# GpSimd blanks the slots of the gathered rows one at a time, each just ahead of its own gather

### Which function is being tuned?

```python
# x: 4096 x 128 float32, adj: 4096 x 4096 int32, an entry is 1 with probability 1/256
def L0(x, adj):                      # in chunks of 128 rows
    mask = adj_chunk != 0
    masked = where(mask[:, :, None], x[None, :, :], neg)
    m = max(masked, axis=1)          # 128 x 128
    return where(any(mask, axis=1)[:, None], m, 0)

x = layernorm(x + L0(x, adj))
x = layernorm(x + L1(x, W, a, adj))  # attention: softmax over neighbours, elu
```

### What was edited?

The two memsets for a group, of 20 and of 10 slots, become 30 memsets of one slot (128 partitions x 128 float32). The memset of a slot is put behind the gather of the slot before it, and each gather waits on a semaphore for the memset of its own slot. The gathers, their order and their number stay.

```diff
--- before.py
+++ after.py
@@ -685,48 +685,52 @@
                 load_second(k)
 
 
-            def blank_direct(g):
-                if g:
+
+            SLOT_AT = [k * GT + t for t in range(GT) for k in range(DIRECT)] + [DIRECT * GT + k for k in range(EXTRA)]
+
+            def blank(g, n):
+                if g and n == 0:
                     pool.wait_ge(direct_read, g)
-                pool.memset(G[:, 0:DIRECT * GT, :], ABSENT).then_inc(blanked, 1)
-
-            def blank_extra(g):
-                if g:
+                if g and n == DIRECT * GT:
                     pool.wait_ge(extra_ready, g)
-                pool.memset(G[:, DIRECT * GT:DIRECT * GT + EXTRA, :], ABSENT).then_inc(blanked, 1)
-
-            def gather_direct(g, tiles):
-                pool.wait_ge(list_ready, g + 1)
-                pool.wait_ge(blanked, 2 * g + 1)
-                for t in tiles:
-                    for k in range(DIRECT):
-                        pool.indirect_dma_start(
-                            out=G[:, k * GT + t, :], out_offset=None, in_=x,
-                            in_offset=bass.IndirectOffsetOnAxis(ap=idx[:, t, k:k + 1], axis=0),
-                            bounds_check=N - 1, oob_is_err=False).then_inc(gathered, 16)
-
-            def gather_extra(g, ks):
-                wait_taken(pool, "index", g + 1)
-                pool.wait_ge(blanked, 2 * g + 2)
-                for k in ks:
+                pool.memset(G[:, SLOT_AT[n], :], ABSENT).then_inc(blanked, 1)
+
+            def gather(g, n):
+                pool.wait_ge(blanked, g * len(SLOT_AT) + n + 1)
+                if n < DIRECT * GT:
+                    t, k = n // DIRECT, n % DIRECT
+                    if n == 0:
+                        pool.wait_ge(list_ready, g + 1)
                     pool.indirect_dma_start(
-                        out=G[:, DIRECT * GT + k, :], out_offset=None, in_=x,
+                        out=G[:, SLOT_AT[n], :], out_offset=None, in_=x,
+                        in_offset=bass.IndirectOffsetOnAxis(ap=idx[:, t, k:k + 1], axis=0),
+                        bounds_check=N - 1, oob_is_err=False).then_inc(gathered, 16)
+                else:
+                    k = n - DIRECT * GT
+                    if k == 0:
+                        wait_taken(pool, "index", g + 1)
+                    pool.indirect_dma_start(
+                        out=G[:, SLOT_AT[n], :], out_offset=None, in_=x,
                         in_offset=bass.IndirectOffsetOnAxis(ap=idx_extra[:, k:k + 1], axis=0),
                         bounds_check=N - 1, oob_is_err=False).then_inc(extra_gathered, 16)
+                if n + 1 < len(SLOT_AT):
+                    blank(g, n + 1)
 
             for g in range(GROUPS + 1):
                 load_adj(g + 1, 0)
                 load_adj(g + 1, 1)
                 if g:
-                    blank_direct(g - 1)
-                    gather_direct(g - 1, (0, 1))
+                    blank(g - 1, 0)
+                    for n in range(DIRECT * GT // 2):
+                        gather(g - 1, n)
                 load_adj(g + 1, 2)
                 if g:
-                    gather_direct(g - 1, (2, 3))
-                    blank_extra(g - 1)
+                    for n in range(DIRECT * GT // 2, DIRECT * GT):
+                        gather(g - 1, n)
                 load_adj(g + 1, 3)
                 if g:
-                    gather_extra(g - 1, range(EXTRA))
+                    for n in range(DIRECT * GT, len(SLOT_AT)):
+                        gather(g - 1, n)
 
 
             pool.wait_ge(ex_listed, 1)
```

### What does the profiler show before the change?

How to read it: one execution, slowest core, us unless ns; L and a number is a source line. 1 busy time by engine, 2 the same in 40 slices (tenths; PEclk the granted TensorE clock), 3 DMA queues, 4 the chain that set the end, 5 groups by cost and what they waited for, 6 DMA issues and landing times.

```text
span 757.0 us, 17269 instructions
## 1 busy us (share of the span) xinstructions
PE 658.7 (87%) x6605; PEld 503.6 (67%) x6675; DVE 601.8 (80%) x1320; ACT 580.4 (77%) x853; POOL 342.9 (45%) x310
## 2 busy tenths in 40 slices
PE   2999999899898998988988598999988989799752
PEld 1556665465555564655654297998977989799741
DVE  5556857988879789878886799986659999989582
ACT  5998888578587587776877878796579999898271
POOL 4100277678676786786776855884000000000030
PEclk9999999999999999999999799999999999999857
DMA  9997656775876786758741522431312323221030
GB/s 174 205 222 152 132 114 130 151 172 101 179 152 130 161 176 136 165 133 154 169 112 54 161 66 74 111 89 43 113 56 64 91 77 92 77 91 43 15 60 17
DMA packets 60512, 87.37 MB, mean 115 GB/s; under 512 B 7714, under 2 KB 33326, under 8 KB 60428
## 3 DMA queue, kind: packets, MB, share of 16 engines
q0 software_dynamic: 27328, 42.14, 32.0%
q1 hardware_dynamic: 33100, 44.10, 18.7%
HBM read 108.12 MB, written 21.04 MB: 171 GB/s over the span
## 4 chain that ended last, share of the span: by engine, by line
DVE 26%; PE 24%; issue 17%; POOL 16%; ACT 13%; DMA 2%; POOLq 0%; DVEq 0%; ACTq 0%
POOL G L703 13%; PE psS L1052 8%; DVE acc L1453 5%; PE psR L1242 4%; DVE x_split L1700 3%; ACT x_split L869 3%; DVE level_head L1489 3%; ACT adj_in L869 3%; PE psA L1023 3%; PE psR L1033 2%; DMA G<-in_x_dram,idx 2%; ACT at_home L781 2%; DVE adj_in L1700 2%; ACT hot L788 2%; PE psR L1327 1%
## 5 line engine op out<-in xcount | busy, mean ns | idle before, releaser
L703 POOL DMA_INDIRECT G<-in_x_dram,idx x160 | 184.6, 1154 | 91.0 <-issue 46.3
L1052 PE MATMUL psS<-hot,x_split 128*128 128x512 bf16 x698 | 198.8, 389 | 20.6 <-DVE acc L1453 12.9
L1453 DVE TENSOR_TENSOR acc<-acc,psS 128x1024 f32<-128x1024 f32 x120 | 145.8, 1215 | 56.4 <-PE psS L1052 56.2
L788 ACT ACTIVATE hot<-psR,is_none 128x512 bf16<-128x512 f32 x256 | 167.4, 701 | 17.1 <-PE psR L1033 15.5
L781 ACT ACTIVATE at_home<-psA 128x1024 fp8e4<-128x1024 bf16 x128 | 133.1, 1040 | 60.5 <-PE psA L1023 60.4
L1052 PEld LDWEIGHTS psS<-hot,x_split 128*128 128x128 bf16 x768 | 73.3, 98 | 83.3 <-DVE acc L1453 18.1
L1067 PEld LDWEIGHTS psC<-taken_book,hot 128*128 128x128 bf16 x1024 | 61.3, 97 | 61.5 <-issue 10.3
L712 POOL DMA_INDIRECT G<-in_x_dram,idx_extra x80 | 90.5, 1132 | 25.5 <-issue 23.8
L1033 PE MATMUL psR<-at_home,first 128*128 128x512 fp8e4 x256 | 99.0, 388 | 3.4 <-ACT hot L788 3.3
L734 POOL DMA_INDIRECT adj_in<-in_adj_dram,exact_idx x4 | 5.1, 1284 | 201.9 <-DVE exact_idx L1987 201.0
L1023 PE MATMUL psA<-ident_bf,adj_in 128*128 128x128 bf16 x1024 | 80.7, 223 | 13.8 <-DVE taken_book L1428 10.4
(11 more groups left out here) (317 smaller groups left out, 1208.3 us busy)
## 6 DMA issues: line engine op xcount, KB each, us to landing
adj_in<-in_adj_dram POOLq DMA_DIRECT2D x28, 1024.0 KB
adjT_dram<-at_home SPq DMA_DIRECT2D x32, 512.0 KB, 3.1
at_home<-adjT_dram SPq DMA_DIRECT2D x32, 384.0 KB, 3.9
adj_in<-in_adj_dram POOLq DMA_DIRECT2D x8, 512.0 KB, 8.3
at_home<-adjT_dram SPq DMA_DIRECT2D x16, 256.0 KB, 2.8
G<-in_x_dram,idx POOLq DMA_INDIRECT x160
own<-in_x_dram SPq DMA_DIRECT2D x8, 256.0 KB
x_dram<-x1w SPq DMA_DIRECT2D x8, 256.0 KB, 3.8
```

The source lines that it names most:

```text
L703: pool.indirect_dma_start(out=G[:, k * GT + t, :], out_offset=None, in_=x, in_offset=bass.IndirectOffsetOnAxis(ap=idx[:, t, k:k + 1], axis=0),
L788: nc.scalar.activation(hot[:, n % 4, :], psR[:, n % 2, :], ACT.Relu, bias=is_none[:, :]).then_inc(hot_ready, 1)
L1052: mm = nc.tensor.matmul(psS[:, b, s % 2 * ROWS:(s % 2 + 1) * ROWS], x_split[:, k, s, :], hot[:, n % 4, :], start=(k == 0), stop=(k == 2))
L1453: V.tensor_tensor(acc_flat, acc_flat, psS[:, b, :], ALU.max).then_inc(free[b], 1)
```

### How fast was the old version?

| | us |
|---|---|
| time, median of 3 runs (lowest to highest) | 756.25 (754.84 to 761.13) |
| the profiled execution, its own time | 758.85 |
| its span in the profile | 757.0 |
| busy: PE, DVE, ACT, POOL | 658.7, 601.8, 580.4, 342.9 |
| the 160 direct gathers (L703), busy | 184.6 |
| the 80 extra gathers (L712), busy | 90.5 |
| share of L703 in the chain that ended last | 13% of the span |
| start of the first direct gather of groups 0 to 7 | 91.89, 142.72, 194.46, 246.06, 298.50, 350.23, 400.50, 460.78 |
| end of the last extra gather of group 7 | 521.17 |

### What happened to the run time?

Run time went up by 12.9%.

The kernel with the change takes 854.75 us (852.17 to 857.08, 10 runs) where the kernel before takes 757.02 us (751.93 to 761.83, 10 runs): a ratio of 1.129, with a 95% interval of 1.126 to 1.132. The profiled execution's span is 853.4 us where it was 757.0.

The account below looks back on a forecast made before the run. The prediction took the first layer to be bound by the loop of direct gathers and VectorE's list. Six turns 94 us, group 7's delay 6 and its series 22, less a few, made 110 more: 866 us, range 805 to 890.

Parts of the forecast that it names:

- hand-over: GpSimd, before each gather: one waiting for a memset right ahead starts 0.85 us after its end, against 0.30 us behind another gather.
- The pitch of the gathers: GpSimd's gathers: from one start to the next, 1.30 us becomes about 2.08, 0.78 us more for a gather.
- The memset itself: GpSimd's memset of one slot, 128 columns: estimated at about 0.23 us from 2.28 us for 2560 columns and 1.18 for 1280.
- A closed loop that counts every lengthening: First layer, direct gathers to VectorE's next list: a turn takes 51.74 us, and a longer gather series lengthens it by as much.
- some slack: GpSimd's extra gathers: 7.8 us longer less 1.18, which uses up the slack of 4.43 and 2.28 us.
- The removal of the large memset gains nothing: GpSimd's 2.28 us memset lies ahead of its wait for the list, still 4.43 us, so removing it gains nothing.
- The size of a turn: Loop of groups 0 to 5: twenty direct gathers add 15.6 us to each turn, 94 us in six turns.
- The last groups: Groups 6 and 7: group 6 delays group 7 by about 6 us; group 7's two series on the chain add some 22.
- a few us: Whole kernel: taken off the added time for gathers now slowed by other things, leaving 110 us more; no exact size given.
- The rival, that the small memset vanishes in the 0.30 us ahead of a gather: Before each gather: pitch stays 1.30 us, time about 755 us; no own chance, but faster 0.02, same 0.03.

### Why was the prediction right in its range and wrong in some of its steps?

**The main cause.** The change costs 98 us (757.02 to 854.75) because each gather has to wait for a memset that GpSimd issued right before it: from the end of that memset to the start of the gather 0.79 us pass. The prediction named this hand-over as the dear part. When the same 240 memsets were issued two gathers ahead, so that each had long ended when its gather came, the gap was 0.17 us and the kernel took 749.86 us, 105 us less than the changed kernel and 1.1% less than the kernel before. What the small memsets cost by their work, their number or contention stands in those 749.86 us too, so it is not the cause of the loss.

The 98 us also hide a gain. The changed kernel no longer has the memset of 20 slots, and the kernel before, with that memset cut to one slot (19 slots of a group left unblanked), took 735.50 us instead of 759.84. Counted from there, the small memsets cost some 14 us (735.50 to 749.86) and the hand-over 105 (749.86 to 854.75).

The Trainium skill, in "Perfetto Trace Analysis", section "Summary: the profiler window per engine type", lists the propagation of a semaphore among what the profile leaves out, for five of its six kinds of instruction; of GpSimd's own it says only that most things can be left out. The trace agrees in so far as the 0.79 us stand in no instruction's busy time, but as idle time ahead of the gather, 177.7 us in all; what they consist of no run shows.

**The pitch of the gathers: right, 3% off.** The prediction had 2.08 us for a gather in place of 1.30; it is 2.01. A gather that waited for a memset of 1.19 us had stood 0.85 us behind it; behind one of 0.22 us it is 0.79. The memset itself was estimated at 0.23 us, where a straight line through the two figures that the prediction names gives 0.2, and takes 0.22.

**A closed loop that counts every lengthening: right for the direct gathers, though another loop bound in the end.** The prediction's loop runs through VectorE's list: 20 direct gathers land, VectorE reduces them and writes the next list, and that releases the next 20. In the mean of six turns a turn grew from 51.4 to 63.7 us (308.6 / 6 and 382.1 / 6), and VectorE's idle time ahead of the reduction from 18.9 to 115.5 us in all. With the single-slot blanks for the 20 direct gathers alone the loss was 74.1 us, of the 94.9 that the change costs against the same runs of the kernel before, and for the 10 extra ones alone 16.0 us: in the kernel before those stood beside the loop with some slack, as the prediction said.

**"The removal of the large memset gains nothing": wrong.** The prediction looked only at GpSimd, where the memset of 2.28 us lay ahead of a wait of 4.43 us. It did not look at what VectorE did at that time. In each of the six turns an instruction of VectorE (level_head, on the way to the list) ended with that memset and took 2.1 to 4.5 us instead of 0.19. In the last group it was another instruction on 64 columns, which took 2.32 us instead of 0.19. Together they lost some 22 us, and with the memset cut to one slot, and 19 slots of a group left unblanked, the kernel before fell by 24 (759.84 to 735.50 us). The profile before had it to be read, as an instruction on 64 columns with 3% of the chain that ended last:

```profile
POOL G L703 13%; PE psS L1052 8%; DVE acc L1453 5%; PE psR L1242 4%; DVE x_split L1700 3%; ACT x_split L869 3%; DVE level_head L1489 3%; ACT adj_in L869 3%; PE psA L1023 3%; PE psR L1033 2%; DMA G<-in_x_dram,idx 2%; ACT at_home L781 2%; DVE adj_in L1700 2%; ACT hot L788 2%; PE psR L1327 1%
```

In the changed kernel the longest of these instructions takes 0.43 us, and in one turn VectorE needs 17.8 us from the start of the reduction to the list (131.85 to 149.66, second fence) where it had needed 21.8 (171.87 to 193.65, first fence):

```profile
171.87 1.22 DVE L1578 TENSOR_TENSOR G<-G 128x1024 f32<-128x1024 f32 x1 [2.12 <-DMA G<-in_x_dram,idx]
...
193.48 0.17 DVE L1543 TENSOR_SCALAR idx<-listed 128x20 uint32<-128x20 f32 x1
```

```profile
131.85 1.23 DVE L1582 TENSOR_TENSOR G<-G 128x1024 f32<-128x1024 f32 x1 [15.27 <-DMA G<-in_x_dram,idx]
...
149.49 0.17 DVE L1547 TENSOR_SCALAR idx<-listed 128x20 uint32<-128x20 f32 x1
```

The Trainium skill says in "SBUF — State Buffer", section "Who interferes with whom", that a VectorE instruction in a two-port mode contends with GpSimd for a pair of ports which whoever issues first holds for a whole instruction, and that `tensor_scalar` is among the operations that can enter such a mode. The trace agrees in that the blocked instruction ends within 0.07 us of the memset. It does not show the order: by the records the VectorE instruction started 2.1 us before the memset (185.57 to 187.71) and was the one that waited. The profile calls its spans on GpSimd rough; what held the instruction in those 2.1 us no run here shows.

**The size of a turn: 15.6 us predicted, 12.2 measured** (73.5 / 6). The prediction took 20 gaps of 0.78 us for what the direct gathers add. In the mean of groups 0 to 5 their series got 12.6 us longer (27.7 to 40.3): it has 19 gaps inside it, each is 0.71 us longer, a load covers one of them, and the gathers themselves took 0.7 us less (21.1 to 20.5 of busy time in a group). This term, 3 us too large in a turn, is 18 of the 20 us by which the six turns were forecast too long.

The time that VectorE won changed the turn little, because another loop overtook the one through the list: GpSimd's own row of work. In a turn of 63.86 us, from 153.77 to 217.63, there are 40.27 us of direct gathers, 19.66 of extra ones and 3.93 of loads, memset and gaps between them. The list was ready at 149.66 us and GpSimd came for it 3 us later; in five of the six turns the list was ready first. Without VectorE's gain the loop through the list would have come to 64.0 us in the mean (51.4 and 12.6, an estimate); with it GpSimd's row makes 63.7. The prediction had said that the extra gathers would just use up GpSimd's slack; with VectorE quicker they lie on the loop. With the direct gathers alone stretched the list was awaited again, and a turn took some 61.6 us.

**The last groups: 28 us predicted (6 and 22), 20.7 measured** (8.4 and 12.3). In the last group the direct gathers took 36.8 us of busy time before and take 29.2 now, so that part of the longer gaps replaces time by which the gathers themselves had been longer. What had made them longer was not tested.

**The sum.** Six turns 73.5, the last groups 20.7, the rest 2.3 (-1.1 and +3.4): 96.5 us by the table's rounded terms, for 96.4 us of span. The prediction's terms come to 122 us (94, 6 and 22), where these stretches grew by 94.2: some 28 too many. It then took off 12 us, as "a few us" for gathers slowed by other things, and no row of its stood behind that figure; that the 110 us came within 12 of the measured 98 is in part owed to it.

**The rival, that the small memset vanishes in the 0.30 us ahead of a gather: false for the change, half true otherwise.** With a wait for the memset right ahead the pitch went to 2.01 us. But with the blanks two gathers ahead the pitch was 1.38, so that of a memset of 0.22 us all but 0.08 did vanish there.

**The clock of TensorE did not set the turns.** In the first layer's stretch its mean granted clock fell from 0.97 to 0.88, so it ran part of that time at the lower of its two levels (1.2 and 2.4 GHz), while it stood idle more: 391 us busy of 430 before, 401 of 524 after. With the blanks two gathers ahead the clock of that stretch is 0.99. In the changed kernel a turn is filled by GpSimd's own work, as added up above, and TensorE is no part of that.

### What carries over to other kernels?

An instruction that waits for the result of the one right ahead of it on the same engine stands idle 0.62 us longer each time here (0.79 against 0.17); with one other gather between them the same instructions took 105 us less. Before a long instruction of GpSimd is called free because GpSimd waits behind it, look at what VectorE's instructions did in those microseconds: one that takes 4.5 us where its like takes 0.19, and ends with GpSimd's, is held up. And when one loop is made longer or shorter, add up the next one: here, in the changed kernel, the loop through VectorE's list and GpSimd's own row of work lie within 4 us of each other, and they have changed places in five of six turns.

### What did the runs show of the hardware that was not expected?

- A memset of one slot issued between two gathers, with its result wanted only one gather later, adds 0.08 us to the pitch of 1.30, not its own 0.22: the gap of 0.30 us ahead of a gather shrinks to 0.17.
- A GpSimd memset of 2.30 us held up a VectorE instruction on 64 columns from before the memset's recorded start, through two loads that GpSimd issued in between (185.57 to 190.07). With a memset of 0.27 us in the same place the instruction ended before the loads (182.43), and the next one ran beside them in 0.26 us (182.47).
- Which instruction is held up depends on where the memset falls. With the single-slot blanks for the extra gathers alone the large memset comes later, and in one turn VectorE's instruction right behind the list took 4.31 us, where the undisturbed ones of its line take 0.16 to 0.20, and ended with the memset (249.80 and 249.77):

```profile
245.49 4.31 DVE L1550 TENSOR_SCALAR has_extra<-listed 128x4 bf16<-128x4 f32 x1
```

```profile
247.48 2.29 POOL L697 MEMSET G<- 128x2560 f32 x1
```
